# Two register reads per engine, paced unit loads and a rearranged prologue in an embedding, attention and expert layer

## What was changed

Each engine reads its table of unit numbers in two goes (7 and 32 values) instead of five, and without bounds checks; TensorE's first go moves into the last attended group. Unit loads run 3, later 5, units ahead of layer 1 instead of 8. The Gelu table is asked for before the last group's rows. In the prologue the DFT's tiles move from `reg_h` to `reg_a`, squares, roots and magnitudes go chunk by chunk, the ids load in two parts onto space of `w2s`, and the memset of the row buffer moves to GpSimd. Stage loads start earlier; three halves are scaled in one pass, with the low part on VectorE. `mall` is copied by VectorE. The sums of squares go to 16 rows of 129 instead of 4 of 516, in one group of four each; values, router tables and the second half of the deviations come after the first scores.

```diff
+SEGS = 4
+SEG = WIN // SEGS
+SEG_ROWS = NG // 2 * SEGS
+LOW_ON_DVE = (0, 1, 2)
+AHEAD = 5
...
-        def unit_values(engine, column, p, low, high):
-
-            turn, count = (0, EARLY) if p < EARLY else (1, min(8, POS - p))
+        def unit_values(engine, column, turn):
+
+            first, last = ((0, EARLY), (EARLY, POS))[turn]
             values = nc.values_load_multi_w_load_instructions(
-                table[0:1, turn, column, p:p + count], engines=[engine], min_val=low, max_val=high)[1]
-            return {p + n: value for n, value in enumerate(values)}
-
-        def new_values(p):
-            return p == 0 or (p >= EARLY and (p - EARLY) % 8 == 0)
+                table[0:1, turn, column, first:last], engines=[engine],
+                skip_runtime_bounds_check_because="the table holds places of a sort of NU units and constants")[1]
+            return {first + n: value for n, value in enumerate(values)}
...
@@ block.sync
+            load_stage(sp, 0)
+            sp.dma_start(pw, proj_w).then_inc(ld_pw, 16)
+            sp.dma_start(pbs[V:V + FR, :], proj_b.partition_broadcast(FR)).then_inc(ld_pw, 16)
             sp.wait_ge(t_zero, 1)
             for b in range(B):
                 sp.dma_start(ta[0:V, b, 0:DE], emb).then_inc(ld_emb, 16)
...
-            load_stage(sp, 0)
-            load_stage(sp, 1)
-
+            for n in range(4, STAGES):
+                if n == STAGES - 1:
+                    sp.wait_ge(dft_done, len(chunks))
+                load_stage(sp, n)
             sp.wait_ge(enc_done, 1)
-            for n in range(2, STAGES):
+            sp.dma_start(mask, masks).then_inc(ld_mask, 16)
+            sp.dma_start(inv_std[KZ - 1:KZ, :, :], frames_of[FR:FR + 1, 0:2, :]).then_inc(one_landed, 16)
+            for n in range(STAGES, 2 * E):
+                wait_stage(sp, n - STAGES)
                 load_stage(sp, n)
-            sp.dma_start(mask, masks).then_inc(ld_mask, 16)
-            for n in range(STAGES, 2 * E):
-                sp.wait_ge(stage_free, n - STAGES + 1)
-                load_stage(sp, n)
...
+            def load_unit(p, ahead):
+
+                if p < XB:
+                    sp.wait_ge(o_done, TPG * (p + 1))
+                wait(sp, l1_done, FT * (p - ahead + 1))
...
             spread_inverse(1)
+            fill(0)
             send_inverse(1)
-            fill(0)
...
@@ block.gpsimd
+            nc.gpsimd.memset(x2w, 0.0).then_inc(fill_ready, 1)
...
             for n in range(2 * E):
-                pair_low(n)
+                if n not in LOW_ON_DVE:
+                    pair_low(n)
...
@@ block.scalar
+                if n >= 2 * E // 2 - 1:
+                    act.wait_ge(z_ready, 2)
+                if n in LOW_ON_DVE:
+                    nc.scalar.activation((w1s, w2s)[n % 2][:, 0, n // 2, :, :].rearrange("p k c -> p (k c)"), stage[n],
+                                         ACT.Copy, scale=W_SCALE).then_inc(pair_hi, 1)
+                    return
...
-            act.wait_ge(m2_done, 2)
-            nc.scalar.activation(root.rearrange("p f j -> p (f j)"), sq_floor, ACT.Sqrt,
-                                 scale=1.0 / DFT_SCALE ** 2).then_inc(root_done, 1)
-            pair_high(0)
-            pair_high(1)
-            act.wait_ge(m_done, 1)
-            nc.scalar.activation(mall[:, :, :].rearrange("p b k -> p (b k)"), bank[5][0:KZ, 0:B * KZ],
-                                 ACT.Copy).then_inc(m_ready, 1)
-            pair_high(2)
+            for c, (first, n) in enumerate(chunks):
+                act.wait_ge(m2_done, c + 1)
+                nc.scalar.activation(root[:, first:first + n, :], m2[:, first:first + n, :], ACT.Sqrt,
+                                     scale=1.0 / DFT_SCALE ** 2, bias=tiny[:, 0:1]).then_inc(root_done, 1)
+            for n in range(6):
+                pair_high(n)
+            deviations(0)
...
-            pair_high(3)
-            pair_high(4)
+            pair_high(6)
...
+            for n in range(7, 13):
+                pair_high(n)
...
             copy_g(0)
-            pair_high(12)
+            deviations(1)
+            nc.scalar.activation(warm[:, 1:2], epsr[:, :], ACT.Exp)
...
             route_exps(last)
+            nc.scalar.activation(warm[:, 0:1], epsr[:, :], ACT.Gelu)
...
@@ block.vector
-            dve.wait_ge(z_ready, 1)
-            nc.vector.memset(x2w, 0.0).then_inc(fill_ready, 1)
...
+            for n in LOW_ON_DVE:
+                dst = (w1s, w2s)[n % 2]
+                dve.wait_ge(pair_hi, n + 1)
+                nc.vector.scalar_tensor_tensor(dst[:, 1, n // 2, :, :].rearrange("p k c -> p (k c)"), stage[n], W_SCALE,
+                                               dst[:, 0, n // 2, :, :].rearrange("p k c -> p (k c)"),
+                                               ALU.mult, ALU.subtract).then_inc(stage_free_v, 1)
...
+            dve.wait_ge(m_done, 1)
+            nc.vector.tensor_copy(mall[:, :, :].rearrange("p b k -> p (b k)"), bank[5][0:KZ, 0:B * KZ]).then_inc(m_ready, 1)
...
             normed(0)
+            times_z(6)
+            times_z(7)
+            dve.wait_ge(ld_mask, 16)
+            scores(0)
+            dve.wait_ge(v_done, 1)
+            centre(tb, bank[2][0:KZ, :].rearrange("p (b c) -> p b c", b=B), 2, v_chain, tb_centred)
+            probs(0)
+            normed(1)
+            last_keys(0)
...
             invert(1)
-            dve.wait_ge(ld_mask, 16)
-            scores(0)
-            normed(1)
-            probs(0)
-            last_keys(0)
...
@@ block.tensor
-                    last = mm(bank[1][V:V + FR, b * DS:(b + 1) * DS], mag[0:kk, j, b * FR:(b + 1) * FR],
+                    last = mm(bank[1][V:V + FR, b * DS:(b + 1) * DS], mag[0:kk, b * FR:(b + 1) * FR, j],
                               pw[0:kk, j, :], start=(j == 0), stop=(j == NFP - 1))
             last.then_inc(enc_done, 1)
 
+            for i in range(10):
+                mm(bank[3][:, :], con[:, 0:P // 2].bitcast(F16), con[:, 0:256].bitcast(F16), start=True, stop=True)
...
+            mz(0)
+            mz(1)
+            sums(0)
+            mz(2)
+            sums(1)
+            mz(3)
+            sums(2)
+            sums(3)
...
             table_times_u(0)
+            sums(6)
+            sums(7)
             scores(0)
+            values()
             turn_u(0)
             turn_probs(0)
+            router_tables()
             table_times_u(1)
...
             for p in range(POS):
-                if new_values(p):
-                    pe.wait_ge(table_ready, 1 if p < EARLY else 2)
-                    expert.update(unit_values(mybir.EngineType.PE, 1, p, 0, E - 1))
+                if p == EARLY:
+                    pe.wait_ge(table_ready, 2)
+                    expert.update(unit_values(mybir.EngineType.PE, 1, 1))
```

More of the change, by code:

```diff
@@ L85 @@
 C_SUM = C_TRI + P
-C_ROW97 = C_SUM + (NG // 2) ** 2
+C_ROW97 = C_SUM + 2 * SEG_ROWS - 1
 C_TOK = C_ROW97 + KZ
@@ L158, in carve @@
             return ap
[L161 to L166, removed]
-        pw = carve(reg_a, 0, P, [NFP, DS])
+        pw = carve(reg_a, 0, P, [NFP, DS])
+        onehot = carve(reg_a, 1312, P, [B * FR, V], F16)
+        root = carve(reg_a, 1312, P, [B * FR, NFP])
+        sq = carve(reg_a, 3424, P, [B * FR, 2, NFP])
+        m2 = carve(reg_a, 5668, P, [B * FR, NFP])
+        mag = carve(reg_a, 6790, P, [B * FR, NFP])
+        assert 1312 >= NFP * DS and 6790 + B * FR * NFP <= 8192
         hc = reg_h[:, :].rearrange("p (t c) -> p t c", c=OW)
@@ L174, in build @@
         zall = carve(reg_z, 0, KZ, [NG, WIN])
-        ids = carve(reg_z, NG * WIN, V, [NG, WIN], I32)
+        w2_flat = w2s[0:V, :, :, :, :].rearrange("p a e f h -> p (a e f h)")
+        ids = [w2_flat[:, at - NG * WIN:at].bitcast(I32) for at in (E * FT * H, 2 * E * FT * H)]
         x2w = carve(reg_z, NG * WIN, P, [RING, ROW])
@@ L216, in build @@
         assert used <= 8960
-        qT, kT, tvT = (carve(reg_a, 4 * TPG * KEYS + k, P, [2, B, KZ]) for k in (
-            2 * WIN, WIN, 2 * WIN + GRP + 2 * TPG * KEYS))
+        qT, kT = (carve(reg_a, 4 * TPG * KEYS + k, P, [2, B, KZ]) for k in (2 * WIN, WIN))
         cut = 0
@@ L374, in load_stage, with pool_lows, wait_stage, wait_weights @@
                           ).then_inc(ld_stage[n % STAGES], 16)
+        def pool_lows(n):
+            return n - sum(m < n for m in LOW_ON_DVE)
+        def wait_stage(eng, n):
+            if n in LOW_ON_DVE:
+                eng.wait_ge(stage_free_v, LOW_ON_DVE.index(n) + 1)
+            else:
+                eng.wait_ge(stage_free, pool_lows(n) + 1)
+        def wait_weights(eng):
+            eng.wait_ge(stage_free, pool_lows(2 * E))
+            eng.wait_ge(stage_free_v, len(LOW_ON_DVE))
         block = ctx.enter_context(nc.Block())
@@ L432, in send_residual @@
                              hout[:, g % 2, :, :]).then_inc(hout_sent[g % 2], 16)
-            def load_units(first, last):
-                sp.wait_ge(table_ready, 1 if last <= EARLY else 2)
```

(151 more changed lines are left out.)

117 lines of the change are left out of this document (35 added, 82 removed).

## What the kernel has to compute

```python
# _L0_tok_ref: token embedding, and the spectrum of the one-hot ids, projected
sig = jax.nn.one_hot(input_ids, V)                     # V = 64, B = 2, L = 2048
mag, T = _stft_mag(sig, window)                        # |rfft| of 33 frames of 64
up = _linear_interp_last(feat, L)
h = concatenate([emb_table[input_ids], transpose(up) @ proj_w.T + proj_b], -1)   # 179 + 77 columns
# _L0_attn_ref on the layer norm of h: window of 5 keys
scores = einsum('bsh,bswh->bsw', Q, Kw) / sqrt(256)
h = h + einsum('bsw,bswh->bsh', softmax(scores), Vw)
# _L0_ffn_ref on the layer norm of h: 8 experts, top 2, at most 1280 rows each
topk_p, topk_i = jax.lax.top_k(softmax(xf @ router_w + router_b), 2)
hid = gelu(einsum('ecd,edf->ecf', buf, w1) + b1, approximate=False)   # D = 256, F = 512
eo = einsum('ecf,efd->ecd', hid, w2) + b2
h = h + zeros_like(xf).at[st].add(eo_flat[slot] * w)
```

## Where the time went without the edit

| what | before |
|---|---|
| median of 3 runs | 423.1 us (422.15 to 424.27) |
| profiled execution: time, span | 421.51 us, 419.7 us |
| busy PE, DVE, ACT, POOL | 338.2, 274.7, 219.6, 218.3 us |
| mean granted TensorE clock | 0.893 |
| share of the chain that ended last: L1480, L1467, issue | 24%, 22%, 5% |
| DMA moved | 62.27 MB |

### Its profile

The page is one execution under the profiler, slowest core; times in us unless marked ns, Lnnn a source line. Parts: engine busy times, 40 slices in busy tenths (PEclk is TensorE's granted clock), DMA queues, the critical chain, the costliest instruction groups (busy, mean ns, idle before and its releaser), DMA issues.

```text
span 419.7 us, 9340 instructions
## 1 busy us (share of the span) xinstructions
PE 338.2 (81%) x2585; PEld 272.8 (65%) x2585; DVE 274.7 (65%) x876; ACT 219.6 (52%) x486; POOL 218.3 (52%) x162
## 2 busy tenths in 40 slices
PE   2177975799797969546998899979997999799980
PEld 2165433576474746334887788868886888688870
DVE  5824668237798788977876566756664777556670
ACT  2145796667586754434554455535553555345550
POOL 1042873600067773577787625676444856625632
PEclk9999995689697795556999999999999999989996
DMA  7908943999445441694359985868665878824522
GB/s 155 290 6 302 381 144 153 393 418 353 169 127 183 152 164 56 144 261 158 107 85 166 151 117 83 124 88 116 91 94 77 109 103 114 105 30 47 59 33 25
DMA packets 82325, 62.27 MB, mean 148 GB/s; under 512 B 55793, under 2 KB 75762, under 8 KB 80899
## 3 DMA queue, kind: packets, MB, share of 16 engines
q1 hardware_dynamic: 68516, 43.04, 38.6%
q0 software_dynamic: 13760, 18.63, 25.6%
HBM read 16.15 MB, written 35.27 MB: 123 GB/s over the span
## 4 chain that ended last, share of the span: by engine, by line
PE 60%; DVE 21%; issue 5%; DMA 4%; ACT 4%; SPq 2%; DVEq 1%; POOL 0%; ACTq 0%; POOLq 0%
PE bank L1480 24%; PE bank L1467 22%; DMA reg_a<-inv_rows 2%; DMA con<-consts 2%; PE bank L1322 2%; DVE reg_z L1110 2%; PE bank L1233 2%; PE bank L1357 1%; PE bank L1377 1%; DVE reg_h L1182 1%; PE bank L1379 1%; PE bank L1333 1%; PE bank L1266 1%; DVE reg_z L778 1%; ACT reg_a L609 1%
## 5 line engine op out<-in xcount | busy, mean ns | idle before, releaser
L536 POOL DMA_INDIRECT out<-reg_h,meta x74 | 116.6, 1575 | 85.0 <-DMA out<-reg_h,meta 32.6
L1467 PE MATMUL bank<-reg_z,w1s 128*128 128x256 f16 x936 | 119.1, 280 | 15.8 <-issue 15.2
L1480 PE MATMUL bank<-w2s,reg_h 128*128 x888 | 111.5, 277 | 4.6 <-DVE reg_h L1182 4.5
L1467 PEld LDWEIGHTS bank<-reg_z,w1s 128*128 x936 | 93.3, 100 | 30.6 <-issue 17.7
L1480 PEld LDWEIGHTS bank<-w2s,reg_h 128*128 128x128 f16 x888 | 87.5, 99 | 16.9 <-issue 5.6
L515 POOL DMA_INDIRECT slot_rows<-reg_z,slots x64 | 65.4, 1023 | 61.1 <-DVE slots L1038 39.2
L709 ACT ACTIVATE reg_a<-bank,b1s 128x256 f32<-128x256 f32 x156 | 73.3, 473 | 38.0 <-PE bank L1467 33.3
L721 ACT ACTIVATE reg_h<-bank,meta 128x256 f32<-128x256 f32 x74 | 35.0, 473 | 72.4 <-PE bank L1480 64.1
L1182 DVE SCALAR_TENSOR_TENSOR reg_h<-reg_a,reg_h 128x256 f16<-128x256 f32 x156 | 66.9, 429 | 5.4
L1188 DVE SCALAR_TENSOR_TENSOR reg_h<-reg_w,meta,reg_h 128x256 f32<-128x256 f32 x74 | 35.9, 486 | 46.0 <-ACT reg_h L721 45.2
L1180 DVE TENSOR_SCALAR reg_h<-reg_a 128x256 f16<-128x256 f32 x156 | 48.0, 308 | 23.1 <-ACT reg_a L709 16.1
(11 more groups left out here) (200 smaller groups left out, 398.9 us busy)
## 6 DMA issues: line engine op xcount, KB each, us to landing
slot_rows<-reg_z SPq DMA_DIRECT2D x8, 1360.0 KB, 10.7
reg_h<-w SPq DMA_DIRECT2D x12, 512.0 KB, 9.2
out<-reg_p SPq DMA_DIRECT2D x8, 512.0 KB, 3.2
reg_w<-w SPq DMA_DIRECT2D x4, 512.0 KB, 10.8
reg_a<-inv_rows SPq DMA_DIRECT2D x8, 193.5 KB
out<-reg_z SPq DMA_DIRECT2D x1, 1280.0 KB, 17.5
out<-reg_h,meta POOLq DMA_INDIRECT x74
reg_a<-masks SPq DMA_DIRECT2D x1, 1056.0 KB, 12.9
```

What stands on the lines that cost most here:

```text
L536: nc.gpsimd.indirect_dma_start(out=out.rearrange("t p c -> (t p) c"), out_offset=bass.IndirectOffsetOnAxis(ap=meta[:, p, s, 0:1], axis=0), ...
L1467: last = mm(bank[(0, 2, 3)[n % 3]][:, 0:UNIT], w1s[:, wp, bass.ds(expert[p], 1), kt, j * P:(j + 1) * P].rearrange("p e c -> p (e c)"), xT[ ...
L1480: last = mm(bank[4 + n % 4][:, 0:H], hT[:, p % 2, hp, f, s * P:(s + 1) * P], w2s[:, wp, bass.ds(expert[p], 1), f, :].rearrange("p e c -> p ...
```

## Expected

It took the prologue's chain to ScalarE's first row copy and TensorE's packed expert stage, with its register reads, as the bounds: 423.1 - 12 - 8 - 1 = 402 us, 8 in 10 between 393 and 411.

## Timing with the edit

The changed kernel takes 514.63 us (median of 10 runs, 510.88 to 519.70), the kernel before 423.49 us beside it (421.47 to 425.83): 91 us slower, where 21 us faster had been forecast.

The account below looks back on a forecast made before the run.

Parts of the forecast that it names:

- without checks: Expert stage: the one remaining register read fetches 32 values at once, unchecked, for about the price of the old one.
- three of four gaps in the expert stage: Expert stage, TensorE packed: three of four register reads vanish, 2.40 + 2.55 + 3.05 = 8.0 us.
- the cheaper first reads and the earlier Gelu table: First register reads and Gelu table load: together put at 1 us saved, an estimate.
- the projection start at 15 to 16 us: Prologue: with the gaps filled, the projection can start when its weights land, at about 15 to 16 us instead of 24.13.
- 12 us of the gain: Prologue before the first attention rows: of 18.7 us of ScalarE idle time, an estimated 12 us is given back.
- the gate that ended last before: Prologue: ScalarE's first row copy, at 84.12 us after waiting 2.33 us for GpSimd's last low part of the expert weight halves.
- The rival that was named: Prologue and expert stage: late second-half inverse rows stall attention, the long read costs several microseconds: 430 us; slower given 0.03.

Follow-up runs that it names:

- two reads alone: The kernel before with two reads per engine (7 and 32 values), ranges named, check at the read skipped; prologue and unit loads as before: 417.96 us, ratio 0.9877.

## Looking back

### Why the prediction was wrong

**The range checks, the main cause.** The forecast called the long register read "without checks" and took that for a small saving. The change dropped the value ranges together with the check at the read, and the trace then has 936 + 888 checks (SEQ_ASSERT) at the lines of TensorE's expert matmuls, L1539 and L1552, where there had been 39, at the reads; with the ranges named and the check at the read skipped TensorE has none. This costs about 95 us. The changed kernel took 514.63 us; with the ranges named again, and all the rest of the change kept, 419.25 us. The kernel before with the range left out on TensorE alone took 518.23 us against 423.71. With the ranges named for TensorE alone the changed kernel took 418.47 us, so the checks of ScalarE, VectorE and SyncE have no measurable share. The sum had no term for this at all. The step that failed is the one that took a read "without checks" as work removed: on TensorE 39 checks at the reads (L360) became 1,824 at the matmuls.

**Why 18 ns become 52.** 95.4 us over 1,824 checks is 52 ns each, though a check's record lasts 18 ns. The starts of the records of TensorE's sequencer and weight loads show the pitch (start us, length ns, operation; the matmul rows, which start with their weight loads, are left out), before and after:

```
290.470  98 LDWEIGHTS
290.486  46 FUSED_REGOPS
290.579  98 LDWEIGHTS
290.610  46 FUSED_REGOPS
290.688  98 LDWEIGHTS

301.863  96 LDWEIGHTS
301.892  18 SEQ_ASSERT
301.968  46 FUSED_REGOPS
302.063  97 LDWEIGHTS
302.093  18 SEQ_ASSERT
302.161  95 LDWEIGHTS
```

Before, register operations follow one another at 124 ns (290.610 - 290.486) where two matmuls in a row have one. In layer 1 only four matmuls in six have one (624 of 936), and the weight loads start 109 ns apart (290.579 - 290.470): as an estimate from these numbers, the register operations take 4 x 124 = 496 ns of the 6 x 109 = 654 of six matmuls. After, a matmul with a register operation takes 200 ns from weight load to weight load (302.063 - 301.863), and one with a check alone 98. Four of the first kind and two of the second make 996 ns for six matmuls of layer 1, against 6 x 109 = 654; some turns are longer, and the 24 of one unit took 4.39 us, or 1,098 ns for six. The sequencer's records now set the pace: a unit of 48 matmuls over both layers takes 8.08 us in place of 5.24, and 5.24 again where only the ranges are named again. In the trace 76 ns pass from the start of an 18 ns check to the next register operation (301.892 to 301.968), so 58 ns are in no record; what fills them it does not show. The mean of 52 ns is lower because a matmul with a check alone follows the one before it by 98 ns (302.161 - 302.063), no more than the 109 of before.

**The price of a read.** The forecast let three of four gaps in the expert stage vanish (8.0 us) and priced a 32-value read like one of 8 values. The price grew with the number of values: on TensorE 2.08 us (median) for 7 or 8 values before, 8.16 us for 32 after. What goes is the register work of the check at the read, about 0.28 us per value with its handling (starts at 363.862 and 364.148 us in the trace of before): in the last of the old gaps this work filled 2.2 of 3.05 us, and for 2.1 of the load's 2.49 us (361.22 to 363.33) matmuls still ran. Beside the long load of two reads alone they also ran for 2.1 us, of 9.11, and the rest stands open; in the changed kernel only for 0.3 us, of 8.16 (245.09 to 245.39). Two reads alone, in the kernel before, gave 417.96 us against 423.71, a gain of 5.8 us (2.7 to 7.8 by the ratio's interval, 0.9816 to 0.9937). By the profiles only 3.5 us of it are the forecast's term: the four gaps sum to 10.81 us, and one of 7.27 us is left. The other 2.5 us come before the first layer-2 matmul, where VectorE's first read no longer checks its values; the forecast had put the cheaper first reads and the earlier Gelu table at 1 us together. The direction was right, the term of 8.0 us more than twice too large. In the changed kernel TensorE's loads took 1.26 us for 7 values (0.18 us per value) and 8.16 us for 32 (0.255): per value the long read cost more.

**The head start of the prologue.** The forecast had the projection start at 15 to 16 us (it did at 16.14, against 24.13 before) and passed 12 us of the gain on to the first row copy and the end. At the first product of the attention groups 11 us were still there (53.69 against 64.70 us). But the first row copy came at 86.24 instead of 84.12 us, and in the profile with the ranges named the first expert matmul starts at 180.7 us, as before. The traces show two things that took it:

- Work was deferred, not removed. Between 53.69 and 84 us the chain that ended last now holds the last two groups' sums (3.55 us), the values (61.32 to 67.18) and the router tables (72.74 to 76.88), 13.5 us together, which had stood ahead of that product. In the windows from 53 to 84 us the granted clock is 0.50, and a matmul of the values takes 632 ns (median) where it took 380 before at 1.00; in the 11 us ahead of them TensorE was busy for 4.29 us, waiting for inverse rows whose store took 9.24 us to land, against 1.51 before: it was issued right after the stage loads, with the DMA engines full (their busy share was 1.06 from 31.5 to 42 us).
- The transfers were held back. SyncE waits for the second half of the inverse deviations before it sends the later slot fills, and that half now comes after the router tables. From 63 to 73.5 us the DMA engines moved 0 GB/s, and the fills then stood ahead of the inverse rows of the fifth group, which VectorE could use at 109.44 us instead of 106.31.

What reaches the end follows the time at which VectorE uses the rows of the fifth group. With two more pairs of fills sent early the kernel took 412.77 us (ratio 0.9759, 0.9681 to 0.9837) against 419.25. With ScalarE's conversions moved up instead, the first row copy came at 81.80 us and the kernel took 419.27: VectorE's wait for those rows merely grew to 7.38 us. In the four profiles of the changed kernel with TensorE's ranges named, VectorE uses the rows at 106.06 to 109.44 us, and from there to the end of the span it is 306.5 to 308.3 us each time; with two reads alone, in the old prologue, it is 306.1 us from 107.52, and in the kernel before 313.4 us from 106.31. So the new prologue did not bring these rows forward, and what was gained came behind them. How much of the 6.5 us between 419.25 and 412.77 is due to the fills stays open: an execution with late fills also reached the rows at 106.29 us, with a clock of 0.78 instead of 0.50 from 63 to 73.5 us. The step that failed in the 12 us is the choice of the path: the forecast looked at the gate that ended last before, ScalarE's first row copy, and not at the one behind it.

**The rival that was named** (430 us: stage loads ahead of the inverse rows, the second half late, a long read that costs several microseconds) described much of what the prologue and the read did, but none of the 91 us. The new pacing of the unit loads and the earlier Gelu table were not tried alone. Together with the new prologue they make no measurable difference: 419.25 us with them and two reads, 417.96 us with the two reads alone, and the intervals of the ratios overlap.

### What to carry to other kernels

Read what an argument does at every use, not only where it stands: in this case, with the check at the read skipped, TensorE had no check where the ranges were named (419.25 us) and one at each of its 1,824 expert matmuls where they were not (514.63 us), and a unit of 48 matmuls took 8.08 us in place of 5.24. Count the sequencer's operations per matmul before and after. When a prologue is pulled forward, follow the head start to the next two gates, and look for stretches in which the DMA engines stand still because a transfer waits in program order behind a late result.

### What the runs showed of the hardware that was not expected

- With an 18 ns check (SEQ_ASSERT) in it, the sequencer's turn for a layer-1 matmul with a register operation took 200 ns (301.863 to 302.063) where it had taken 124 (290.486 to 290.610), and a check cost 52 ns of the kernel's time on the mean (95.4 us over 1,824).
- The time of a register read from the table in SBUF grew with the number of values: on TensorE 1.26 us for 7 values and 8.16 us for 32 in the changed kernel, 0.28 us for each further value between the two; 1.51 and 9.11 us with two reads alone.
- After the 7.27 us gap of the kernel with two reads alone the granted clock was 0.50 of full speed from 234 to 238 us (the first two groups of 12 matmuls took 2.74 and 2.27 us instead of 1.31 each), and 1.00 again from 240 us on, so this gap cost 2.4 us more than its length. After the old gaps of 2.81, 2.40 and 2.55 us the clock stayed at 1.00.
- The same prologue ran at different clocks in different executions: from 63 to 73.5 us the granted clock was 0.50 with all ranges named and 0.78 with TensorE's alone, and the first row copy came at 85.99 and 83.05 us.
